# First scores ahead of the sums of batches 2 and 3, half a projection ahead of the first transpose of maxima

## The diff under test

TensorE: `scores(0)` comes before `first_squares(2)`. Of `project(3)`, the first half comes before `turn_top(0)` and the second half stays where the whole was. ScalarE: the squares of batches 4 and 5 (`square_x(3)`) come before `root1(2)`, and those of batches 6 and 7 (`square_x(4)`) before `take_qk(1)`. GpSimd: `add_squares(2)` comes before `cut_top(0)`.

```diff
@@ TensorE
             turn_qk(0)
             project(2, (0,))
-            pe.wait_ge(qk_ready, 1)
+            scores(0)
             first_squares(2)
-            scores(0)
             project(2, (1,))
             turn_qk(1)
+            project(3, (0,))
             turn_top(0)
             for s in range(B):
@@
                 if s == 0:
-                    project(3)
+                    project(3, (1,))
@@ ScalarE
             root1(1)
             square_x(2)
             take_qk(0)
+            square_x(3)
             root1(2)
-            square_x(3)
+            square_x(4)
             take_qk(1)
             take_top(0)
-            square_x(4)
             for s in range(B):
@@ GpSimd
             pool.wait_ge(topz_ready, 1)
+            add_squares(2)
             cut_top(0)
-            add_squares(2)
             add_squares(3)
```

## What the kernel has to compute

```python
h = ada_rms(x, time_emb, ln1_w, ln1_tw)          # x * rsqrt(mean(x^2)) * w * (1 + t @ tw.T)
q, k, v = h @ Wq.T, h @ Wk.T, h @ Wv.T           # 8 heads of 32; one of 32; one of 32
q, k = apply_rope(q, pos), apply_rope(k, pos)
attn = softmax(einsum('bkgsd,bktd->bkgst', q, k) / sqrt(32))
x = x + (attn @ v) @ Wo.T
h = ada_rms(x, time_emb, ln2_w, ln2_tw)
return x + (silu(h @ Wg.T) * (h @ Wu.T)) @ Wd.T
```

## Where the time went without the edit

| what | before |
|---|---|
| median of 3 executions | 127.42 us (126.92 to 128.57) |
| profiled execution: its own time | 126.87 us |
| profiled execution: span of the core | 124.9 us |
| TensorE matmul busy | 117.4 us (94%) |
| VectorE, ScalarE, GpSimd busy | 75.6, 57.9, 32.5 us |
| share of TensorE in the chain that ended last | 86% |

### Profiler output for the unedited kernel

How to read it: one execution, slowest core, us unless ns; L and a number is a source line. 1 busy time by engine, 2 the same in 40 slices (tenths; PEclk the granted TensorE clock), 3 DMA queues, 4 the chain that set the end, 5 groups by cost and what they waited for, 6 DMA issues and landing times.

```text
span 124.9 us, 2166 instructions
## 1 busy us (share of the span) xinstructions
PE 117.4 (94%) x808; PEld 87.9 (70%) x808; DVE 75.6 (61%) x155; ACT 57.9 (46%) x113; POOL 32.5 (26%) x45
## 2 busy tenths in 40 slices
PE   6989799999999995899999999999999999999990
PEld 6957487666764651784788788788887887878860
DVE  2879795877974625489492928564456453255342
ACT  4395576887766669970443677510111101110100
POOL 1026346325441610099599300000000000000000
PEclk9999999999999999999999999999999999999999
DMA  2899990000000000000000000000400000000004
GB/s 59 241 318 387 391 336 5 0 5 0 3 5 0 0 5 0 0 0 0 0 5 0 0 0 0 0 0 0 168 0 5 0 0 0 0 0 3 0 0 168
DMA packets 5209, 6.57 MB, mean 53 GB/s; under 512 B 720, under 2 KB 3152, under 8 KB 5200
## 3 DMA queue, kind: packets, MB, share of 16 engines
q1 hardware_dynamic: 5056, 6.44, 15.1%
q10 hardware_dynamic: 144, 0.00, 0.1%
HBM read 5.40 MB, written 1.05 MB: 52 GB/s over the span
## 4 chain that ended last, share of the span: by engine, by line
PE 86%; DMA 4%; ACT 3%; DVE 2%; SPq 1%; issue 1%; POOL 0%; DVEq 0%; POOLq 0%
PE r_banks L223 12%; PE r_banks L225 12%; PE r_banks L224 12%; PE x_bank L262 7%; PE x_bank L223 6%; PE x_bank L225 6%; PE x_bank L224 6%; PE r_banks L290 4%; DMA wqkv_s<-in_wqkv 4%; PE x_bank L335 3%; PE y_bank L273 2%; PE r_banks L305 2%; PE v_bank L329 2%; PE x_bank L329 2%; PE x_bank L343 2%; PE v_bank L335 1%
## 5 line engine op out<-in xcount | busy, mean ns | idle before, releaser
L539 ACT ACTIVATE gate<-r_banks 128x512 f32<-128x512 f32 x16 | 9.5, 598 | 38.5 <-PE r_banks L225 38.4
L223 PE MATMUL r_banks<-h_h,w_h 128*128 128x512 f32 x64 | 25.9, 405 | 1.0 <-DVE h_l L708 1.0
L717 DVE TENSOR_TENSOR act<-r_banks,gate 128x512 f32<-128x512 f32 x16 | 11.0, 690 | 23.8 <-PE r_banks L225 20.1
L225 PE MATMUL r_banks<-h_h,w_l 128*128 128x512 f32 x64 | 25.3, 395 | 0.0
L224 PE MATMUL r_banks<-h_l,w_h 128*128 128x512 f32 x64 | 25.1, 393 | 0.0
L817 POOL TENSOR_TENSOR w_l<-w_s,w_h 128x512 fp32r<-128x512 f32 x12 | 16.7, 1407 | 17.0 <-ACT w_h L463 17.0
L223 PEld LDWEIGHTS r_banks<-h_h,w_h 128*128 128x128 f32 x64 | 12.0, 188 | 4.4 <-issue 1.4
L721 DVE TENSOR_TENSOR act_l<-act,act_h 128x512 fp32r<-128x512 f32 x16 | 14.0, 874 | 0.5
L224 PEld LDWEIGHTS r_banks<-h_l,w_h 128*128 128x128 f32 x64 | 12.0, 188 | 3.1 <-issue 0.2
L225 PEld LDWEIGHTS r_banks<-h_h,w_l 128*128 128x128 f32 x64 | 12.0, 188 | 3.1
L223 PE MATMUL x_bank<-act_h,w_h 128*128 128x512 f32 x32 | 12.7, 398 | 0.0
(11 more groups left out here) (104 smaller groups left out, 167.6 us busy)
## 6 DMA issues: line engine op xcount, KB each, us to landing
w_s<-in_weights SPq DMA_DIRECT2D x13, 256.0 KB, 6.4
x<-in_x_t SPq DMA_DIRECT2D x3, 256.0 KB, 5.4
out_t<-x SPq DMA_DIRECT2D x3, 256.0 KB, 2.0
tw_s<-in_tw SPq DMA_DIRECT2D x2, 256.0 KB, 4.1
wqkv_s<-in_wqkv SPq DMA_DIRECT2D x1, 320.0 KB, 4.8
x<-in_x_t SPq DMA_DIRECT2D x2, 128.0 KB, 2.8
out_t<-x SPq DMA_DIRECT2D x2, 128.0 KB, 1.9
ident<-in_consts SPq DMA_DIRECT2D x1, 64.0 KB, 5.0
```

Source lines behind the costliest of these rows:

```text
L223: pe.matmul(dst, wh, xh, start=first, stop=False)
L225: return pe.matmul(dst, wl, xh, start=False, stop=last)
L539: nc.scalar.activation(gate[:, n % 2, :], r_banks[:, n % 2, :], ACT.Silu).then_inc(g_free, 1)
L717: ve.tensor_tensor(act[:, n % 2, :], r_banks[:, 2 + n % 2, :], gate[:, n % 2, :], ALU.mult).then_inc(u_free, 1)
```

## Expected

TensorE's order was taken to bound the kernel, with no work added or removed. About 0.5 us gained by the second transpose of maxima stays: 127.4 less 0.5 is 126.9, perhaps slightly less; predicted 126.8 us, within 125.9 to 127.8.

## On the chip

| what | before | after |
|---|---|---|
| median | 127.43 us (126.91 to 129.14, 20 executions) | 126.67 us (125.95 to 128.35, 20 executions) |
| profiled execution: its own time | 126.87 us | 126.39 us |
| span of the core | 124.9 us | 124.4 us |

What follows compares the result with a forecast made beforehand.

Steps and rivals of the forecast that it cites:

- TensorE sets the end: Whole kernel: TensorE's queue runs nearly without a gap, so about 0.5 us gained by the second transpose carries to the end.
- The first transpose comes 0.25 us sooner: First transpose of maxima on TensorE: comes near 14.8 us, not 15.07, needing the second copy of queries and keys.
- the copy would hardly move: Second copy of queries and keys, ahead of the first transpose of maxima: ends at 14.71 us and hardly moves.
- The half projection fills TensorE up to the first transpose: TensorE's 0.89 us hole before the first transpose of maxima: a half projection of about 0.6 us fills it to about 14.75.
- The cut of the maxima ends 0.6 us sooner: Cut on GpSimd before the first transpose of maxima: with scores 0.6 us sooner, ends near 14.4 instead of 15.0 us.
- The second transpose comes 0.5 us sooner: Second transpose of maxima on TensorE: starts near 18.5 us instead of 18.99.
- held by the copy of the third batch's queries and keys, which moves by 0.25 us only: Before the second transpose of maxima: the chain through exponentials and copy, ending at 18.79 us, moves 0.25 to about 18.5.
- not TensorE but work on the other engines sets the pace between the two transposes: Before the second transpose of maxima: TensorE alone would arrive at 18.1 us; copy and cut end about 18.5 and 18.35.
- The way to a slower kernel: Last pair's squares before the second copy wait for their load: copy 0.6 us later, transpose at 15.4, time 127.7 us.

## Review

### Why the prediction was close, and where its steps missed

The kernel became faster by a ratio of 0.9954 (0.9933 to 0.9974), 126.67 us at the median; 126.8 within 125.9 to 127.8 had been predicted, with 0.5 us gained. **The main cause: TensorE waited less in front of the first transpose of maxima, by two moves on its own queue that add up. The earlier scores bring this transpose forward; the half projection, taken from behind it into the wait, brings the second transpose closer to it.** The row of the first transpose shows 0.89 us of waiting before, 0.67 us with the earlier scores alone and 0.35 us with the half projection moved alone. With the earlier scores alone 0.35 us were gained at the last transpose of maxima, with the half projection moved alone 0.29 us, and with both 0.64 us. With TensorE's new order, but the squares and their sums left in their old places on ScalarE and GpSimd, the same 0.63 us came.

Point by point:

- *TensorE sets the end, so what is gained by the second transpose stays.* Right. 0.69 us were gained at the second transpose of maxima, 0.63 at the third, 0.64 at the last and 0.66 at the last additions.
- *The first transpose comes 0.25 us sooner, since not the cut of the maxima but the copy of the second batch's queries and keys sets it.* Right: it came 0.32 us sooner (4.05 us behind the first transpose of queries and keys, for 4.37). With the cut ended 0.27 us earlier still, by one wait added on GpSimd, it did not move. That the copy would hardly move missed by a little: it ended 0.11 us sooner (3.90 for 4.01), because the scores, the sums and the half projection behind them took TensorE 1.76 us up to the second transposes of queries and keys in the new order, and 1.89 in the old. With the old order and only the half projection of batch 3 moved it was 1.89 again; why the order matters there stays open.
- *The half projection fills TensorE up to the first transpose.* Wrong: some 0.3 us of waiting were left (0.84 us from the start of the half projection to the transpose, of which it takes 0.54). With the earlier scores alone, the projection whole and behind it, the first transpose came just as early (4.05 us). The busy times of matmul rows overlap their successors; from one start to the next the half projection takes 0.54 us, as it took out of the wait when it was moved alone (0.89 to 0.35).
- *The cut of the maxima ends 0.6 us sooner, near 14.4 us.* It missed: counted from the first transpose of queries and keys, it ended 0.37 us sooner (3.94 for 4.31). VectorE had a scaling of the rotation that took 0.76 us instead of 0.20 some time before, and took its maximum late; with the scaling back at 0.20, by the wait added on GpSimd, the cut ended at 3.67. That the miss cost nothing was luck: the copy came as late.
- *The second transpose comes 0.5 us sooner, held by the copy of the third batch's queries and keys, which moves by 0.25 us only.* This is the term that was mis-sized. The start of the copy moved by 0.66 us (6.94 for 7.60): it had waited 0.20 us for TensorE's transposes before, which its row said, and the first half of the projection, out of their way, ended that wait. So the cut of the maxima set the second transpose (the cut ended 7.55 us behind the first transpose of queries and keys, the transpose began at 7.60), and the gain was 0.69 us. That not TensorE but work on the other engines sets the pace between the two transposes was right: with the whole projection moved ahead, they stood 3.53 us apart for 3.55, and TensorE waited 0.63 us.
- *The way to a slower kernel, squares that wait for their load in front of a copy*, did not occur: the copy started at the same point (3.41 us behind the first transpose of queries and keys) with these squares ahead of it and with them behind it, where other squares stood in front.

The span fell by 0.5 us only, as the weights of the projection landed 0.17 us later in the profiled execution after.

### What to carry to other kernels

When two waits follow each other on the engine that sets the end, a move that shortens the first and one that fills it add up only until another releaser takes over: list for each wait all that it needs, with the time at which each is ready, and take the waits for the moved engine out of those times too. Filling a wait with work from behind it pays as far as the next wait leaves room: half the projection paid, the whole lost 0.22 us again. Read the cost of a matmul from start to start, not from its busy time.

### What the runs showed of the hardware

GpSimd can hold VectorE up for the length of its own instruction, and a start 0.01 us ahead is enough. First the timeline of the changed kernel, then that of the kernel with the whole projection ahead, VectorE and GpSimd near 8.3 us; this part of the queues is the same in both:

```profile
8.31 0.21 DVE L639 TENSOR_TENSOR turn<-trig,rstd 128x48 f32<-128x48 f32 x1 [0.71 <-ACT trig L558]
8.56 1.04 POOL L803 TENSOR_TENSOR norm<-x,gain 128x512 f32<-128x512 f32 x1 [7.62 <-DMA x<-in_x_t]
```

```profile
8.31 1.04 POOL L801 TENSOR_TENSOR norm<-x,gain 128x512 f32<-128x512 f32 x1 [7.37 <-DMA x<-in_x_t]
8.32 1.09 DVE L637 TENSOR_TENSOR turn<-trig,rstd 128x48 f32<-128x48 f32 x1 [0.57 <-ACT trig L556]
...
11.30 0.52 PE L273 MATMUL y_bank<-ident,turned 128*128 128x128 f32 x3 [0.46 <-DVE turned L665]
```

Where VectorE began first, its multiplication took 0.21 us, as in all six traces of these kernels in which it began ahead here (by 0.08 to 0.25 us). Where GpSimd began 0.01 us ahead, it took 1.09 us and ended 0.06 us behind GpSimd's, and the wait is shown as busy time. The 0.76 us above is the same kind of multiplication, begun 0.03 us behind a sum of 0.72 us on GpSimd (10.65 for 10.62); an added wait on GpSimd took it back to 0.20. The Trainium skill, SBUF — State Buffer, section Who interferes with whom, says that a VectorE instruction with two inputs in SBUF contends with a GpSimd instruction that reads SBUF, and that "Issue order, not op shape, decides who blocks." The trace agrees: both inputs of the multiplication lie in SBUF, and begun behind GpSimd it lasts 1.09 us for 0.21, about GpSimd's 1.04 us. In the kernel with the whole projection ahead, the first transpose of queries and keys stood at 3.74 us behind the first projection instead of 3.17 in the changed kernel, 0.57 us, about as much as the whole change brought. Whether such turns make up the scatter between executions was not tried.
